# A decoder layer on one core: where the mixture-of-experts stage gets its first operands from, and when its weights are issued

**Trace summary.** How to read it: one execution, slowest core, us unless ns; L and a number is a source line. 1 busy time by engine, 2 the same in 40 slices (tenths; PEclk the granted TensorE clock), 3 DMA queues, 4 the chain that set the end, 5 groups by cost and what they waited for, 6 DMA issues and landing times. The chain is left out here.

```text
span 1558.0 us, 29815 instructions
## 1 busy us (share of the span) xinstructions
PE 1392.3 (89%) x10360; PEld 984.7 (63%) x10360; DVE 819.3 (53%) x1975; ACT 829.3 (53%) x2365; POOL 666.2 (43%) x744
## 2 busy tenths in 40 slices
PE   3899999999999999989979999996588899989965
PEld 1566577667657657756756776674266577766633
DVE  4545554565655565475536645633253544556355
ACT  4556665765565566546646664562244444444413
POOL 2454554554554455436435544533351160432072
PEclk9999999999999999989989998998799999999988
DMA  7080101101200210110020111007712452453241
GB/s 205 1 289 25 41 21 53 35 21 41 68 21 21 67 41 22 53 36 21 21 66 21 41 35 35 12 15 236 267 58 66 136 190 80 132 156 116 89 129 60
DMA packets 101533, 118.58 MB, mean 76 GB/s; under 512 B 17942, under 2 KB 90179, under 8 KB 101392
## 3 DMA queue, kind: packets, MB, share of 16 engines
q1 hardware_dynamic: 81376, 75.80, 15.3%
q10 hardware_dynamic: 13872, 24.09, 4.7%
q0 software_dynamic: 6144, 16.79, 3.4%
HBM read 64.61 MB, written 52.04 MB: 75 GB/s over the span
## 5 line engine op out<-in xcount | busy, mean ns | idle before, releaser
L1101 PE MATMUL ps_work<-w_qkv_split,x_transposed_split 128*128 128x512 f16 x1152 | 290.2, 393 | 15.5 <-DVE x_transposed_split L1208 8.5
L1347 ACT ACTIVATE probs<-ps_s,score_bias 128x144 f32<-128x144 f32 x512 | 187.6, 379 | 184.3 <-DVE score_bias L1227 184.2
L1034 POOL TENSOR_TENSOR roped<-rot_cos,rot_sin 128x512 f32<-128x512 f32 x128 | 165.8, 1296 | 143.4 <-DVE rot_sin L1223 143.2
L1101 PEld LDWEIGHTS ps_work<-w_qkv_split,x_transposed_split 128*128 128x128 f16 x1152 | 110.7, 101 | 137.4 <-issue 37.3
L1043 POOL TENSOR_TENSOR probs<-probs,sum_reciprocal 128x512 f32<-128x512 f32 x128 | 137.7, 1076 | 136.5 <-DVE sum_reciprocal L1234 136.5
L1220 DVE TENSOR_TENSOR rot_cos<-ps_work,rope_scaled 128x512 f32<-128x512 f32 x128 | 87.4, 683 | 89.4 <-PE ps_work L1101 84.0
L1629 DVE SCALAR_TENSOR_TENSOR silu_gate<-ps_m,silu_gate 128x352 f32<-128x352 f32 (+2 forms) x102 | 57.3, 561 | 139.0 <-PE ps_m L1593 71.7
L1227 DVE TENSOR_REDUCE score_bias<-ps_s 128x4 f32<-128x576 f32 x128 | 96.1, 751 | 55.2 <-PE ps_s L1123 54.4
L1529 POOL DMA_INDIRECT x_scores<-values_by_expert,pair_place x64 | 62.7, 980 | 145.8 <-DMA values_by_expert<-pairs_out 98.8
L535 POOL TENSOR_TENSOR x_scores<-x_scores,x_max 128x1232 f32<-128x1232 f32 x32 | 71.9, 2248 | 119.1 <-DVE x_max L720 119.1
L1715 ACT ACTIVATE silu_gate<-ps_m 128x352 f32<-128x352 f32 (+2 forms) x102 | 50.3, 493 | 107.5 <-PE ps_m L1556 66.5
(11 more groups left out here) (220 smaller groups left out, 2972.4 us busy)
## 6 DMA issues: line engine op xcount, KB each, us to landing
expert_split<-expert_weights_split ACTq DMA_DIRECT2D x27, 384.0 KB, 2.6
tokens_by_expert<-zero_rows SPq DMA_DIRECT2D x2, 4992.0 KB, 25.9
x_then_y<-tokens_by_expert SPq DMA_DIRECT2D x78, 128.0 KB
values_by_expert<-pairs_out SPq DMA_DIRECT2D x78, 128.0 KB, 1.7
x_then_y<-in_x SPq DMA_DIRECT2D x8, 512.0 KB, 4.2
x_rows<-x_heads_then_x SPq DMA_DIRECT2D x8, 512.0 KB, 4.9
x_split_rows<-x_transposed_split SPq DMA_DIRECT2D x8, 512.0 KB, 2.7
x_split_loaded<-x_split_rows SPq DMA_DIRECT2D x8, 512.0 KB, 6.7
```

What stands on the lines that cost most here:

```text
L1034: pool.tensor_tensor(roped[:, k, :, :].rearrange("p h (s j) -> p s h j", s=2), rot_a[:, k % 2, :].rearrange("p (s h j) -> p s h j", s=2, h=8),
L1101: ins = pe.matmul(at, xT[:, s % 2, zx, h, :], wqkv[:, zw, h, ch * 512:(ch + 1) * 512], start=(h == 0 and z == 0), stop=(h == KD - 1 and z ...
L1347: ins = act.activation(prob[:, 4 * k + h, :], ps_s[:, h % 2, (h // 2) * NK:(h // 2 + 1) * NK], ACT.Exp, bias=nm[:, 4 * k + h:4 * k + h + 1 ...
```

**Timings so far.**

| | before |
|---|---|
| median of 3 runs, us | 1555.43 (1553.52 to 1556.37) |
| profiled execution, us | 1560.06, span 1558.0 |
| mean granted clock of TensorE | 0.96 |
| TensorE matmuls (PE) busy | 1392.3 us, 89% of the span |
| VectorE / ScalarE / GpSimd busy | 53% / 53% / 43% |
| PE busy in 1062 to 1073 us of the span | 0.07 of 11.00 us |
| PE busy in 1100 to 1120 us | 2.89 of 20.00 us |
| PE busy in 1120 to 1140 us | 20.00 of 20.00 us |
| DMA from 1062 to 1073 / 1073 to 1078 / 1078 to 1100 / 1100 to 1120 us | 214 / 360 / 359 / 347 GB/s |
| DMA from 1120 to 1140 / 1140 to 1160 us | 31 / 50 GB/s |

**Task.**

```python
x = layernorm(x + segment_attention(x))         # 16 heads of 64, segments of 128, 16 memory keys, RoPE
x = layernorm(x + cross_attention(x, ctx))      # 16 heads of 16, 77 context rows
# the experts, h = x:
probs = softmax(x @ gate_w.T); topk_w, topk_i = top_k(probs, 2)       # 8 routed experts, two for each token
combine = sum(one_hot(topk_i) * (topk_w / sum(topk_w)))
g = x @ w_gate[e]; u = x @ w_up[e]; eo[e] = (silu(g) * u) @ w_down[e]  # 256 -> 352 -> 256
out = sum_e combine[:, e] * eo[e]
out = out + sigmoid(x @ shared_gate_w.T) * ((silu(x @ sw_gate) * (x @ sw_up)) @ sw_down)   # shared expert
x = layernorm(x + out)
```

**Change tried.** The shared expert's three split matrices get tiles of their own (`c.shared`), which the first block loads from DRAM at the step that loads tile 4. The split rows of tile 0 are loaded in the first block too, at a step of tile 6's cross-attention, into the buffer that tile 5's rows left (`c.first`). The second block's first piece now loads the split rows of tiles 1 and 2, the rows to scatter of tiles 0 and 1 and the base rows of tiles 0 to 3. The weights of the eight routed experts are issued one expert at a time, with every other piece of the shared expert from the fifth on. The computation is the same.

```diff
--- before.py
+++ after.py
@@ -168,7 +168,7 @@
     pieces = [[("up", tiles[0], 0)]]
     for j in tiles:
         pieces += [[("up", j, 1), ("hi", j, 0)], [("up", j, 2), ("hi", j, 1)],
-                   [("hi", j, 2)] + ([("split_rows", j + 2)] if j + 2 in tiles else [])]
+                   [("hi", j, 2)] + ([("split_rows", j + 2)] if j + 2 in tiles and j > 0 else [])]
         pieces += ([[("up", j + 1, 0)]] if j != tiles[-1] else []) + [[("down", j, 0)], [("down", j, 1)]]
     return pieces
 
@@ -200,10 +200,11 @@
 
 def expert_steps():
 
-    loads = [("weights", NE), ("split_rows", 0), ("split_rows", 1), ("sources", 0), ("sources", 1)] + [("base", j) for j in range(GT)]
-    filler = [loads + [("weights", e) for e in range(NE)]]
+    filler = [[("split_rows", 1), ("base", 0), ("sources", 0), ("split_rows", 2), ("sources", 1)] + [("base", j) for j in range(1, GT)]]
     for n, piece in enumerate(shared_steps(list(range(GT)))):
         filler.append(piece)
+        if n % 2 == 0 and 4 <= n < 4 + 2 * NE:
+            filler[-1] = piece = piece + [("weights", n // 2 - 2)]
         if n % 3 == 1 and n // 3 < 2 * GT:
             j, u = n // 6, n // 3 % 2
             filler[-1] = piece + [("scatter", j, u)] + ([("sources", j + 2)] if u == 1 and j + 2 < GT else [])
@@ -444,6 +445,11 @@
         self.qcmp = sb("tile_past_expert", [P, NQ, NE])
         self.qexp = sb("tile_expert_f", [P, NQ])
         self.texp = sb("tile_expert", [P, GROUPS, NQ], I32)
+        self.shared = [sb("shared_gate_split", [P, 2, KD, IP], F16), sb("shared_up_split", [P, 2, KD, IP], F16),
+                       sb("shared_down_split", [P, 2, len(IT), D], F16)]
+        self.first = self.xy[:, 2, :, :].rearrange("p t d -> p (t d)").bitcast(F16).rearrange("p (z k t) -> p z k t", z=2, k=KD)
+        self.s_shared = sem("shared_weights_loaded")
+        self.s_first = sem("first_split_loaded")
         self.w_dram = [nc.dram_tensor(f"expert_split{n}", [P, 2 * KD * IP], F16, kind="Internal").ap() for n in range(3 * E)]
         self.x2_dram = nc.dram_tensor("x2_rows", [TOKENS, D], F32, kind="Internal").ap()
         self.x2s_dram = nc.dram_tensor("x2_split_rows", [TILES * P, 2 * KD * TT], F16, kind="Internal").ap()
@@ -1006,6 +1012,16 @@
                         sp.sem_inc(c.s_wait, 1)
                         for rows_of in c.pairs_dram:
                             sp.dma_start(rows_of.rearrange("(t p) d -> p t d", p=P), bcast(zero[:, :], 1, NQ)).then_inc(s_zero, 16)
+                if step == ("load", 4):
+                    sp.wait_ge(s_ewst, 16 * 3)
+                    sp.sem_inc(c.s_wait, 1)
+                    for part, mat in enumerate(c.shared):
+                        sp.dma_start(mat.rearrange("p z k i -> p (z k i)"), c.w_dram[3 * NE + part]).then_inc(c.s_shared, 16)
+                if step == ("to", TILES - 2, 0):
+                    sp.wait_ge(c.s_x2, NB * (TILES - 2))
+                    sp.wait_ge(c.s_x2ss, 16 * (TILES - 2))
+                    sp.sem_inc(c.s_wait, 1)
+                    sp.dma_start(c.first.rearrange("p z k t -> p (z k t)"), c.x2s_dram[0:P, :]).then_inc(c.s_first, 16)
                 cross_sync(sp, c, step)
                 if step[0] == "cr" and step[1] % TB == TB - 1 and step[1] + 1 < TILES:
                     cross_sync(sp, c, ("load_ctx", step[1] + 1))
@@ -1375,9 +1391,9 @@
         def sem(name):
             return ctx.enter_context(nc.semaphore(name))
 
-        wg = sb("w_gate_split", [P, 2, KD, E, IP], F16)
-        wu = sb("w_up_split", [P, 2, KD, E, IP], F16)
-        wd = sb("w_down_split", [P, 2, E, len(IT), D], F16)
+        wg = sb("w_gate_split", [P, 2, KD, NE, IP], F16)
+        wu = sb("w_up_split", [P, 2, KD, NE, IP], F16)
+        wd = sb("w_down_split", [P, 2, NE, len(IT), D], F16)
         ln_final = [sb(f"ln_final_{part}", shape) for part, shape in (
             ("stats", [P, NB, 6]), ("mean_var", [P, NB, 2]), ("rstd", [P, NB]),
             ("shift", [P, NB]))]
@@ -1397,7 +1413,7 @@
         ps_m = ctx.enter_context(nc.psum_tensor("ps2_m", [P, 4, 512], F32))
         rm = Ring(sem, "x_matrix", 4)
         c.use_banks(nc, ctx, sem, "last_work", 4)
-        s_ffn = [sem("routed_weights_loaded"), sem("shared_weights_loaded")]
+        s_ffn = sem("routed_weights_loaded")
         s_static = sem("expert_static_ready")
         s_final = sem("final_norm_chain")
         s_froot = sem("final_roots_ready")
@@ -1438,9 +1454,9 @@
             def load_weights(e):
                 for part, mat in enumerate((wg, wu)):
                     sp.dma_start(mat[:, :, :, e, :], c.w_dram[3 * e + part].rearrange("p (z k i) -> p z k i", z=2, k=KD)
-                                 ).then_inc(s_ffn[e // NE], 16)
+                                 ).then_inc(s_ffn, 16)
                 sp.dma_start(wd[:, :, e, :, :], c.w_dram[3 * e + 2].rearrange("p (z n d) -> p z n d", z=2, n=len(IT))
-                             ).then_inc(s_ffn[e // NE], 16)
+                             ).then_inc(s_ffn, 16)
 
             for step in EXPERTS:
                 kind = step[0]
@@ -1450,7 +1466,7 @@
                     load_weights(step[1])
                 if kind == "split_rows":
                     j = step[1]
-                    if j >= 2:
+                    if j >= 3:
                         sp.wait_ge(*rm.full(M_USE["up", j - 2, len(IT) - 1] + 1))
                     if j == TILES - 1:
                         sp.wait_ge(c.s_x2ss, 16 * TILES)
@@ -1545,15 +1561,19 @@
 
                     j, n = step[1:]
                     if n == 0:
-                        pe.wait_ge(s_ffn[1], 16 * 3)
-                        pe.wait_ge(s_x2s[j % 2], 16 * (j // 2 + 1))
+                        if j == 0:
+                            pe.wait_ge(c.s_shared, 16 * 3)
+                            pe.wait_ge(c.s_first, 16)
+                        else:
+                            pe.wait_ge(s_x2s[j % 2], 16 * ((j + 1) // 2))
+                    rows_of = c.first if j == 0 else x2s[:, j % 2]
                     m0, m = IT[n]
-                    for w, mat in enumerate((wg, wu)):
+                    for w, mat in enumerate(c.shared[0:2]):
                         u = use + w
                         pe.wait_ge(*rm.free(u))
                         for k in range(KD):
                             for p, (zw, zx) in enumerate(PASSES):
-                                ins = pe.matmul(ps_m[0:m, u % 4, :], mat[:, zw, k, NE, m0:m0 + m], x2s[:, j % 2, zx, k, :],
+                                ins = pe.matmul(ps_m[0:m, u % 4, :], mat[:, zw, k, m0:m0 + m], rows_of[:, zx, k, :],
                                                 start=(k == 0 and p == 0), stop=(k == KD - 1 and p == 2))
                         ins.then_inc(rm.filled[u % 4], 1)
                 if kind == "down":
@@ -1564,7 +1584,7 @@
                         for n, (m0, m) in enumerate(IT):
                             for p, (zh, zw) in enumerate(PASSES):
                                 ins = pe.matmul(at[:, (t % 2) * D:(t % 2 + 1) * D],
-                                                hS[0:m, n, zh, t * P:(t + 1) * P], wd[0:m, zw, NE, n, :],
+                                                hS[0:m, n, zh, t * P:(t + 1) * P], c.shared[2][0:m, zw, n, :],
                                                 start=(n == 0 and p == 0), stop=(n == len(IT) - 1 and p == 2))
                     ins.then_inc(filled, 1)
                 if kind == "turn":
@@ -1580,7 +1600,7 @@
                     g = q // NQ
                     if q % NQ == 0:
                         pe.wait_ge(c.s_place, (g + 1) * PLACE_STEPS)
-                        pe.wait_ge(s_ffn[0], 16 * 3 * NE)
+                        pe.wait_ge(s_ffn, 16 * 3 * NE)
                         pe.sem_inc(s_epace, 1)
                     expert[q] = pe.value_load(c.texp[0:1, g, q % NQ:q % NQ + 1], min_val=0, max_val=(NE - 1) * IP)
                     pe.wait_ge(*rm.done(M_USE["turn", q]))
```

**Forecast.** The prediction took TensorE to bound this stretch once the loads are in. Savings of 8.8 and 17.1 us of idle time, plus 2.4 us of slow clock each, sum to 30.7 us; forecast 1525.5 us, range 1520 to 1533.

**Outcome.** New time over old: 0.9866, so faster.

| | before | after |
|---|---|---|
| median, us (4 runs each, 1553.52 to 1559.68 and 1531.46 to 1539.44) | 1555.9 | 1535.25 |
| ratio of after to before, 95% interval | | 0.9866, 0.9833 to 0.9898 |
| the same two kernels timed again, us (11 and 6 runs) | 1558.68 | 1536.4 |
| ratio of that timing, 95% interval (not the quotient of the two medians, which is 0.9857) | | 0.9843, 0.9820 to 0.9866 |
| profiled execution, us; its span | 1560.06; 1558.0 | 1534.96; 1532.9 |

By the medians the change makes the kernel faster by 20.7 us in the first timing and by 22.3 us in the second. The second ratio gives 24.5 us (1558.68 x 0.0157; 21 to 28 us by its interval). The spans of the two profiled executions differ by 25.1 us. The predicted gain was 30 us.

What follows compares the result with a forecast made beforehand.

Steps and rivals of the forecast that it cites:

- two stops of TensorE: Idle time before the second block's first shared matmul (8.8 us less) and before tile 2's first shared matmul (17.1 us less).
- TensorE's second stop: Before tile 2's first shared matmul: its rows issued ahead of all routed weights, saving 17.1 us, plus 2.4 us of slow clock.
- The early operands: Start of the second block: first matmul's operands loaded earlier, TensorE starting 8.8 us sooner, with about 2.4 us less slow clock.
- Other engines' chains, which caught up in the stops: Engines other than TensorE, around the removed stops: their work may show as 1 to 2 us of new waiting.
- the sum of the prediction: Both stops and their slow clock together: 30.7 us, all on the path.
- the slow clock after each stop: Two groups of six matmuls after each stop, at 2.72 us where 1.46 is usual; about 2.4 us saved per stop.
- The weights came in time: Last four experts' weights held on SyncE until about 1101, needing some 14 us; routed work starts near 1140.
- wait for scattered rows: After tile 1's scatters: the wait of 4.57 us stays, perhaps a little longer.
- The additional loads in the attention: Shared weights' 1.15 MB loaded in the first block while DMA is nearly idle; added cost called small.

**Why the prediction was wrong.**

The prediction was a gain of 30 us, with 1525.5 us as the time and 1533 us as the upper bound of its range. Measured were 1535.25 us. The gain was 20.7 us by those medians, 22.3 us by the medians of the longer timing (24.5 us by its ratio). The direction was right, and so was which two stops of TensorE would go: the one between the attention and the first shared matmul, and the one before tile 2's shared matmuls. One term was mis-sized. The stretch from the last group of attention matmuls to the first transpose of routed rows, where the two kernels differ, went from 109.81 to 85.06 us in the profiles.

**The main cause.** Most of the gain is TensorE's second stop. Before the change, the rows of tile 2 stood in SyncE's order behind 24 weight transfers, and TensorE sat idle for 17.11 us and then ran 4.4 us at a granted clock of 0.50 to 0.51, the lower of its two levels (1.2 and 2.4 GHz). With the routed weights in portions and nothing else changed, the stretch took 90.25 us: 19.56 us less, where 19.5 us were forecast for this stop (17.1 of idle time and 2.4 of slow clock). With the rows of tiles 1 and 2 ahead, but the weights in a burst again, tile 2 ran without a stop beside 358 GB/s, and TensorE waited 4.11 us for tile 3's rows, which then stood behind the burst. So the place behind the burst does it, not the load on the DMA engines as such. The Trainium skill, "DMA: Bandwidth & Descriptors", section "Queues, rings and completion order", says that each DMA engine takes the descriptors of a ring in the ring's order; the trace agrees, with tile 3's rows in that kernel issued at 1100.28 us, behind the weights, and their first matmul at 1109.52.

**The early operands.** The forecast was that TensorE starts 8.8 us sooner and saves 2.4 us of slow clock, 11.2 us. It started 9.05 us sooner after the attention (13.82 us to 4.77), at full speed: its first six matmuls took 1.46 us instead of 2.72. With nothing in the way this is worth 11.2 us in the stretch. That is the difference between a kernel with early and one with late first operands (79.11 and 90.31 us), both with the routed weights in portions and with tile 0's first four scatters moved behind the norm's root. Their medians, 1528.84 and 1540.02 us, differ by as much, but in part by luck: behind the stretch the kernel with late operands was 3.9 us shorter.

**The step that failed.** "Other engines' chains, which caught up in the stops, may show 1 to 2 us" should have been 6 us. I moved TensorE's start by 9 us and did not ask how far GpSimd's would follow. The rows that it scatters are still loaded in the second block of instructions, and its first scatter came only 5.0 us sooner after the attention. Before, it began 3.7 us after the first shared matmul (1076.81 and 1073.12 us); after, 7.7 us after it (1070.57 and 1062.87). On GpSimd the reciprocal root of the next norm stands behind four scatters. Its inputs were ready at 1069.9 us, and it ran at 1075.68. TensorE, which needs the normed rows next, waited 3.07 us. Its transposes, paced by ScalarE and the slower clock, then took 2.43 us where 0.87 is usual, and the 18 matmuls behind them 3.19 us where 1.97 is usual (each from its start to the next group's). With these four scatters moved behind the root, and nothing else, the stretch took 79.28 us instead of 85.06 and the kernel 1529.68 instead of 1536.4 us. That stretch is 30.53 us shorter than before, where the sum of the prediction was 30.7. The sum came out so near because two small errors cancel: TensorE started 9.05 us sooner and not 8.8, and the slow clock after each stop was worth 2.2 us and not 2.4.

The Trainium skill, "Perfetto Trace Analysis", section "Tensor Engine Instruction (MATMUL, LD_WEIGHTS)", says that ScalarE, VectorE and GpSimd work strictly first in, first out. The trace agrees: the ready root stood 5.8 us behind the scatters.

**What held.** The weights came in time, although SyncE held the last four experts' until 1106.72 us and not, as forecast, until about 1101. The last weights left at 1118.26 us, and the first routed transpose was at 1143.16, after a wait for scattered rows of 4.33 us (4.57 before). The additional loads in the attention cost nothing that can be seen: the last attention matmuls began at 1058.10 us, before at 1059.30. As this start lies anywhere between 1054.60 and 1063.47 us in eight profiles, a cost of 1 or 2 us would not show.

**The range.** It was too narrow on two counts. Its upper end allowed for 7.5 us of loss, and 6 us of it were used up by GpSimd. The rest is the spread of the executions: the changed kernel's four runs differ by 8 us (1531.46 to 1539.44) and gave a gain of 20.7 us, where the profiles gave 25.1. Two profiles of this kernel have the same stretch within 0.1 us and differ by 3.8 us ahead of it.

**What stays open.** With the portions alone the median was 1535.3 us, as low as with the whole change (1536.4), although its stretch is 5.1 us longer. So no timing here shows that the early operands made the changed kernel as it stands any faster; only the stretch does. In the profiles most of this is made up in the last part, from the first routed transpose to the end: 385.8 us, and 385.1 us in the other kernel with portions and late operands, against 388.7 to 390.0 us in the six other profiles. No run here shows what makes that part shorter.

**What to carry to other kernels.**

When a wait of one engine goes, look at what every other engine did in that time in its own order: work that was early enough only because the busiest engine was late becomes the next wait. Here a small step of a chain (a root of 0.23 us) stood behind four transfers whose data had moved forward by 5 us, where TensorE moved by 9. And in a queue that is served in order, put what is needed first ahead of a burst; cutting the burst up helps only those behind it. Where executions differ by 8 us, a stretch cut at fixed instructions settles 5 us that medians of four runs don't. But it says nothing of the parts around it, and those have to be compared as well.

**What the runs showed of the hardware.**

TensorE's clock after a pause, in the kernel after. The rows are stretches: length, busy time and instructions of PE, PEld, DVE, ACT and POOL, then PE's granted clock, the DMA share and GB/s.

```profile
1066.00:1075.00 9.00, 9.00 (x52) 5.11 (x50) 5.29 (x14) 2.82 (x5) 3.52 (x4) 1.00 1.09 364
1075.00:1078.40 3.40, 0.36 (x4) 0.08 (x2) 0.00 (x0) 0.71 (x2) 2.57 (x6) 1.00 1.06 363
1078.40:1080.80 2.40, 1.94 (x8) 1.40 (x9) 0.53 (x1) 2.33 (x5) 1.81 (x2) 0.82 1.09 381
1080.80:1084.00 3.20, 3.20 (x20) 2.36 (x19) 0.95 (x3) 0.68 (x2) 2.85 (x4) 0.60 0.41 150
1084.00:1090.00 6.00, 6.00 (x22) 2.75 (x21) 2.16 (x4) 1.79 (x3) 4.92 (x7) 1.00 0.66 207
```

The clock stayed at full level during the pause of 3.07 us, fell only when TensorE was at work again (0.82, then 0.60), and was back at full level from 1084 us on: 18 matmuls of the `down` group took 3.35 us in place of 2.13. In the kernel with early operands and the weights in a burst it went the same way after waits of 3.81 and 4.11 us: 1.00 in the last microsecond ahead of the first matmul, 0.50 one to two microseconds after it. After the pause of 1.99 us at 1062.87 nothing slowed. So a wait of 3 us cost 6 us in all: the wait, the pacing by ScalarE and the clock. In the pauses of 11.05 and 17.11 us of the kernel before, the clock fell while TensorE was idle (1.00 in 1064 to 1066 us and 0.50 in 1068 to 1073; 1.00 in 1102 to 1104 us and 0.50 in 1106 to 1117.6), and it was at 0.50 from the first matmul on.

Matmuls of 512 columns began 0.43 us apart at the lower level (their weight loads in the kernel before at 1073.50, 1073.93 and 1074.36 us). At the higher level groups of six began 1.29 us apart, that is 0.216 us for one. The Trainium skill, "TensorE: Matmul & The Clock Gate", section "Wait — 56ns, not 53.3ns?", gives 426.7 ns from start to start at 1.2 GHz and 215.7 ns at 2.4 GHz; the trace agrees with both.

SyncE's loads, with the first scatters beside them, moved 364 GB/s while matmuls ran at full clock (1066 to 1075 us), and no group of matmuls there was longer for it (1.46 us for six of 512 columns).
